# Moving half of the diffusion into the second search, and sharing the first search between VectorE and ScalarE

## The edit

ScalarE counts three of the eleven tiles in the first search; the passes and the emptying of TensorE's banks are one interleaved list on ScalarE. The products with the column half (`u2`) run after the second logits, beside the second search, with their banks emptied between ScalarE's passes there. The second-step product and the product with `hT` are summed in one PSUM group, so GpSimd adds 44 tiles in place of 66. SyncE's bias stores are interleaved with the stores of the transposed adjacency. The flags of a search are combined by two transposes on TensorE and a VectorE maximum in place of a GpSimd reduction. The first group of products no longer runs between the logits of the first step.

```diff
-MINE = (T, 7)
+MINE = (8, 7)
...
+        def rows_due(i, n, m):
+
+            passes = 2 * (T - MINE[0])
+            passed = 15 * (i * passes + 2 * n + m + 1)
+            return sum(sum(LENGTHS[:k + 1]) * passes <= passed for k in range(ROWS_DONE))
+
...
-            for b, (c0, cw) in enumerate(CHUNKS):
+            def store_bias(tiles):
...
+            for b, tiles in enumerate((range(0, 2), range(2, 4), range(4, 5))):
+                store_bias(tiles)
+                store_adjT(b)
+            store_bias(range(5, T))
...
-            for stage in range(6):
+            for stage in range(3):
                 for t in range(T):
                     pool.wait_ge(s_part, n + 1)
...
+            def diffuse(u, w):
+
+                for t in range(T):
+                    step_done(times_hT(bank(step_bank(), D, ROWS[t]), u[:, :, 1, :], t))
+                pe.wait_ge(*step_freed(steps_made[0] - 1))
+                for t in range(T):
+                    dst = bank(step_bank(), D, ROWS[t])
+                    for kd in range(KD):
+                        nc.tensor.matmul(dst, hT[:, kd, t * P:t * P + ROWS[t]], u[:, kd, 0, :], start=(kd == 0), stop=False)
+                    for k in range(T):
+                        last = nc.tensor.matmul(dst, adjT[0:ROWS[k], k, t * P:t * P + ROWS[t]], w[0:ROWS[k], k, :],
+                                                start=False, stop=(k == T - 1))
                     step_done(last)
...
+            diffuse(u1, v)
+            any_row(0)
             attention_step(0, h)
...
+            project_qk(1, xaT)
             logits(1)
+            diffuse(u2, v2)
+            any_row(1)
             attention_step(1, v)
...
+            rows_taken = 0
+            for i in range(FAST[0]):
+                act.wait_ge(s_cand[0], i + 1)
+                for n in range(T - MINE[0]):
+                    for m in range(2):
+                        share_pass(0, i, n, m)
+                        due = rows_due(i, n, m)
+                        for n_row in range(rows_taken, due):
+                            take_rows(n_row)
+                        rows_taken = due
+            for n_row in range(rows_taken, ROWS_DONE):
+                take_rows(n_row)
...
+            cols_taken = 0
+            for i in range(FAST[1]):
+                act.wait_ge(s_cand[1], i + 1)
+                for n in range(T - MINE[1]):
+                    for m in range(2):
+                        share_pass(1, i, n, m)
+                    if n % 2:
+                        due = min(2 * (cols_taken // 2 + 1), T) if cols_taken < T else cols_taken + 1
+                        for n_col in range(cols_taken, min(due, 2 * T)):
+                            take_cols(n_col)
+                        cols_taken = min(due, 2 * T)
+            for n_col in range(cols_taken, 2 * T):
+                take_cols(n_col)
             attention(1)
```

More of the change, by code:

```diff
@@ L100, in graph_layers @@
         v = slot_v[:, 0:T * D].rearrange("p (t d) -> p t d", t=T)
+        v2 = h
+        xaT = slot_h[:, 0:KD * N].rearrange("p (k n) -> p k n", k=KD)
         pT = slot_p[:, :].rearrange("p (s k n) -> p s k n", s=2, k=T)
@@ L109, in graph_layers @@
         side = slot_k[:, 0:2 * N].bitcast(fp16).rearrange("p (i s n) -> p i s n", i=2, s=2)
-        equal_sums = [slot[:, c0:c0 + N // 2].bitcast(fp16) for slot, c0 in ((slot_t, 0), (slot_u, 8 * D))]
+        equal_sums = [slot[:, c0:c0 + N // 2].bitcast(fp16) for slot, c0 in ((slot_r, 0), (slot_u, 8 * D))]
         u1 = slot_u[:, 0:4 * D].rearrange("p (k s d) -> p k s d", k=KD, s=STEPS)
@@ L276, in graph_layers @@
         s_cut_known, s_side = sem("cut_known"), sem("side_of_cut")
-        s_span, s_ratio, s_cand, s_excess = sem("span"), sem("ratio"), sem("cand"), sem("excess")
-        s_flags, s_flags_all = sem("flags"), sem("flags_all")
+        s_span, s_ratio = sem("span"), sem("ratio")
+        s_cand, s_excess = ([sem(f"{n}_step{i}") for i in range(STEPS)] for n in ("cand", "excess"))
+        s_flags, s_flags_tr = sem("flags"), sem("flags_transposed")
         s_x_final, s_hg = sem("x_final"), sem("hg")
@@ L293, in graph_layers @@
         TL, RL = T - 1, ROWS[-1]
-        DIFFUSED = 6 + 4 * T
-        L3_LOADS = 16 * (2 + 4 * KD + 5)
+        ROWS_DONE = 6 + 2 * T
+        XA_DONE = ROWS_DONE + T
+        U3_DONE = XA_DONE + T
+        V2_DONE = U3_DONE + T
+        COLS_DONE = V2_DONE + T
+        L3_LOADS = 16 * (2 + 4 * KD + 5)
+        LENGTHS = [11] * 6 + [1] * T + [6] * T
+        def rows_due(i, n, m):
+            passes = 2 * (T - MINE[0])
+            passed = 15 * (i * passes + 2 * n + m + 1)
+            return sum(sum(LENGTHS[:k + 1]) * passes <= passed for k in range(ROWS_DONE))
         KEEP, PART, BOTH = range(3)
-        kinds = [KEEP] * 6 + ([BOTH] * T + [PART] * T) * 2 + [KEEP] * T + [BOTH] * T + [PART] * T
+        kinds = [KEEP] * XA_DONE + [BOTH] * T + [KEEP] * T + [PART] * 2 * T
         def step_freed(n):
@@ L347, in _, with store_adjT @@
             sp.dma_start(beta_b, beta.partition_broadcast(P)).then_inc(s_gb_in, 16)
-            for b, (c0, cw) in enumerate(CHUNKS):
+            def store_bias(tiles):
+                for t in tiles:
+                    sp.wait_ge(s_bias, t + 1)
+                    sp.dma_start(bias_dram[t * P:t * P + ROWS[t], :],
+                                 bias_ring[t % 2][0:ROWS[t], :]).then_inc(s_bias_out[t % 2], 16)
+            def store_adjT(b):
+                c0, cw = CHUNKS[b]
                 sp.wait_ge(s_adjT_act, (6, 11, 17)[b])
@@ L368, in _ @@
             sp.dma_start(y_dram[TL * P:N, :], v[0:RL, TL, :]).then_inc(s_x_out, 16)
-            sp.wait_ge(s_step, DIFFUSED)
+            sp.wait_ge(s_x_out, 32)
+            sp.wait_ge(s_step, COLS_DONE)
+            for u in range(2):
+                sp.dma_start(stage_in[u], Wk[u * P:(u + 1) * P, :]).then_inc(s_stage[u], 16)
+            sp.dma_start(h[:, 0:TL, :], rows_of(y_dram, 0, TL)).then_inc(s_x_back, 16)
+            sp.dma_start(h[0:RL, TL, :], y_dram[TL * P:N, :]).then_inc(s_x_back, 16)
             sp.dma_start(bias[:, 0:TL, :], rows_of(bias_dram, 0, TL)).then_inc(s_adj_again, 16)
             sp.dma_start(bias[0:RL, TL, :], bias_dram[TL * P:N, :]).then_inc(s_adj_again, 16)
[L374 to L386, removed]
+            for u in range(2, 6):
+                sp.wait_ge(s_w_lo, u - 1)
                 w = (Wk, Wq, Wv)[u // KD]
@@ L459, in _ @@
             last.then_inc(s_ones, 1)
-            def any_row(s):
-                pool.wait_ge(s_flags, s + 1)
-                nc.gpsimd.partition_all_reduce(flags_all, flags, P, bass.bass_isa.ReduceOp.max).then_inc(s_flags_all, 1)
             for t in range(T):
@@ L483, in _ @@
             pool.wait_ge(s_beta, T)
+            for t in range(T):
+                pool.wait_ge(s_step_taken, 6 + T + t + 1)
+                nc.gpsimd.tensor_tensor(y[0:ROWS[t], t, :], y[0:ROWS[t], t, :], h[0:ROWS[t], t, :],
+                                        ALU.add).then_inc(s_y_add, 1)
             n = 0
-            for stage in range(6):
+            for stage in range(3):
                 for t in range(T):
                     pool.wait_ge(s_part, n + 1)
-                    if stage:
-                        pool.wait_ge(s_y_add, n - T + 1)
-                    nc.gpsimd.tensor_tensor(y[0:ROWS[t], t, :], (y if stage else h)[0:ROWS[t], t, :],
+                    pool.wait_ge(s_y_add, n + 1)
+                    nc.gpsimd.tensor_tensor(y[0:ROWS[t], t, :], y[0:ROWS[t], t, :],
                                             rings[0:ROWS[t], n % 4, :], ALU.add).then_inc(s_y_add, 1)
                     n += 1
-                    if stage == 5 and SPLIT_AFTER.get(t, POOL_UNITS) < POOL_UNITS:
+                    if stage == 2 and SPLIT_AFTER.get(t, POOL_UNITS) < POOL_UNITS:
                         u = SPLIT_AFTER[t]
@@ L499, in _ @@
                                                 ALU.subtract).then_inc(s_w_lo, 1)
[L500 to L503, removed]
             for t in range(T):
@@ L583, in _, with project_qk @@
             transpose_rows(1, h, s_h_rows, T)
-            def project_qk(s):
+            def project_qk(s, hT):
                 wait_hT(1 + s)
@@ L593, in project_qk, with logits @@
                         last.then_inc(s_proj, 1)
-            def logits(s, beside=None):
+            def logits(s):
                 pe.wait_ge(s_proj_taken, 6 * (s + 1))
@@ L608, in logits @@
                     last.then_inc(s_logit, 1)
-                    if beside:
-                        beside(t)
             steps_made = [0]
@@ L646, in attention_step, with any_row @@
                 product(T - 1)
[L648 to L656, removed]
+            def any_row(s):
+                pe.wait_ge(s_flags, s + 1)
+                for part in range(2):
+                    last = nc.tensor.transpose(bank(0)[0:1, part * P:(part + 1) * P], flags[:, part:part + 1], ident[:, :])
+                last.then_inc(s_flags_tr, 1)
```

(87 more changed lines are left out.)

## What the kernel has to compute

```python
h = relu(layernorm(x));  x = x + layer0(h, adj)
h = relu(layernorm(x));  x = x + layer1(h, adj, W1, W2, W3, U1, U2, U3, gamma, beta)   # the change is here
h = relu(layernorm(x));  x = x + layer2(h, adj, ...)        # 8 heads of attention, the larger half of the time
h = relu(layernorm(x));  x = x + layer3(h, adj, ...)

def layer1(X, S, ...):                       # X is 1354 x 256, S is 1354 x 1354, two steps
    S = S + eye(n)
    Rf = S / clip(S.sum(axis=1, keepdims=True), 1e-12)       # row half of the diffusion
    Rb = S / clip(S.sum(axis=0), 1e-12)[:, None]             # column half
    Xf = Xb = Xa = X;  Z = 0
    for s in range(2):
        A = adj_from_feats(Xa, W1, W2, W3)   # softmax of the logits over the fewest largest
                                             # entries of each row that hold 0.9 of the mass
        Xf = Rf @ Xf;  Xb = Rb @ Xb;  Xa = A @ Xa
        Z = Z + (Xf @ U1[s] + Xb @ U2[s] + Xa @ U3[s])
    Y = X + Z
    return layernorm(Y) * gamma + beta
```

## Baseline

| what | us |
|---|---|
| median of 3 runs | 1866.24 (1860.56 to 1868.79) |
| the profiled execution, its span | 1866.5, 1864.7 |
| first search, from its first candidate (171.1) to its result (378.3) | 207.2 |
| its 7 halvings (171.1 to 316.9) | 145.8 |
| one halving of the first search before GpSimd starts to add (171.14 to 189.70) | 18.56 |
| second search, from its first candidate (524.4) to the first side of the cut (718.3) | 193.9 |
| one halving of the second search (524.36 to 537.45) | 13.09 |
| one column group of the first product (11 matmuls of 591 ns) | 6.5 |
| TensorE in 516 to 718: busy, granted clock | 1.02, 0.50 |
| TensorE in 163 to 381: busy, granted clock | 186.26, 0.94 |

### Its profile

One profiled execution on the slowest core, in us unless ns is written; L12 is line 12 of the kernel. 1 busy time (PEld: TensorE's weight loads), 2 busy tenths in 40 slices (PEclk: granted clock), 3 DMA queues, 4 the chain that ended last, 5 costly groups with the idle time before them and its releaser, 6 DMA issues.

```text
span 1864.7 us, 24981 instructions
## 1 busy us (share of the span) xinstructions
PE 1506.7 (81%) x10081; PEld 1145.7 (61%) x10081; DVE 1203.7 (65%) x1998; ACT 787.2 (42%) x1191; POOL 210.6 (11%) x157
## 2 busy tenths in 40 slices
PE   5969999579800003768999999999999999998998
PEld 5833586467200002657686777868687786966787
DVE  3377999942479998985646556464655646466481
ACT  4724202064488803555434344343444444344220
POOL 3690425100100000330000000000000000000001
PEclk8989999789755555978999999999999999999999
DMA  8312000300100000110543525163452525378000
GB/s 314 122 77 70 1 0 1 152 6 30 46 0 0 0 0 0 46 51 1 103 70 70 102 34 113 31 110 58 84 89 49 103 36 104 53 159 184 1 4 27
DMA packets 269379, 116.69 MB, mean 63 GB/s; under 512 B 248614, under 2 KB 260376, under 8 KB 268500
## 3 DMA queue, kind: packets, MB, share of 16 engines
q1 hardware_dynamic: 269268, 115.14, 26.7%
HBM read 36.39 MB, written 17.44 MB: 29 GB/s over the span
## 4 chain that ended last, share of the span: by engine, by line
PE 71%; issue 16%; DVE 8%; ACT 3%; DMA 1%; POOL 0%; SPq 0%; DVEq 0%; POOLq 0%; ACTq 0%
PE psum L694 27%; PE psum L760 17%; PE psum L531 14%; PE psum L537 5%; PE psum L632 3%; PE psum L650 3%; DVE slot_u L1383 2%; DMA slot_b<-in_adj 1%; DVE slot_b L1398 1%; DVE slot_k L1385 1%; PE psum L640 1%; PE psum L606 1%; DVE slot_a L1213 1%; DVE small L1146 0%; DVE slot_r L1512 0%
## 5 line engine op out<-in xcount | busy, mean ns | idle before, releaser
L760 PE MATMUL psum<-slot_h,slot_p 128*128 128x256 f16 (+2 forms) x2904 | 330.5, 272 | 0.6 <-DVE slot_x L1521 0.6
L694 PE MATMUL psum<-slot_k,slot_v 128*128 128x512 f16 (+2 forms) x1584 | 318.0, 355 | 12.7 <-DVE slot_b L1512 6.9
L760 PEld LDWEIGHTS psum<-slot_h,slot_p 128*128 128x128 f16 (+2 forms) x2904 | 286.1, 99 | 35.2 <-DVE slot_x L1521 0.9
L640 PE MATMUL psum<-ident,slot_b 128*128 128x128 f32 (+3 forms) x242 | 37.4, 315 | 270.5 <-DVE slot_b L1398 270.5
L694 PEld LDWEIGHTS psum<-slot_k,slot_v 128*128 128x128 f16 (+1 forms) x1584 | 156.8, 99 | 156.3 <-DVE slot_b L1512 8.2
L1266 DVE SCALAR_TENSOR_TENSOR slot_p<-slot_b,small 128x1354 f32<-128x1354 f32 (+1 forms) x147 | 242.2, 1713 | 1.8 <-DVE small L1251 1.6
L1074 ACT ACTIVATE psum<-psum,small 128x1354 f32<-128x1354 f32 (+1 forms) x88 | 119.9, 1362 | 271.5 <-DVE small L1497 271.5
L640 PEld LDWEIGHTS psum<-ident,slot_b 128*128 128x128 f32 (+3 forms) x242 | 32.3, 165 | 275.9 <-DVE slot_b L1398 274.7
L694 PE MATMUL psum<-slot_t,slot_b 128*128 128x170 f16 x2304 | 175.6, 237 | 2.5 <-DVE slot_t L1464 2.5
L694 PEld LDWEIGHTS psum<-slot_t,slot_b 128*128 128x128 f16 x2304 | 173.1, 97 | 3.2 <-DVE slot_t L1464 2.8
L1493 DVE CUSTOM_DVE_ANT_0 psum<-psum,slot_a 128x1354 f32<-128x1354 f32 (+1 forms) x88 | 138.2, 1571 | 37.1 <-PE psum L694 37.1
(11 more groups left out here) (201 smaller groups left out, 2251.2 us busy)
## 6 DMA issues: line engine op xcount, KB each, us to landing
bias<-slot_u SPq DMA_DIRECT2D x10, 677.0 KB, 3.3
slot_a<-bias SPq DMA_DIRECT2D x1, 6770.0 KB
slot_b<-adj_transposed SPq DMA_DIRECT2D x10, 677.0 KB, 4.9
slot_b<-in_adj SPq DMA_DIRECT2D x2, 2708.0 KB, 15.5
adj_transposed<-slot_a SPq DMA_DIRECT2D x2, 2560.0 KB
slot_w<-in_L_gnn_Wout SPq DMA_DIRECT2D x8, 256.0 KB, 3.1
adj_transposed<-slot_a SPq DMA_DIRECT2D x1, 1650.0 KB
slot_u<-in_L_gnn_U SPq DMA_DIRECT2D x6, 256.0 KB, 4.3
```

The lines of the kernel that those rows point to most:

```text
L640: last = nc.tensor.transpose(bank(3 * (t % 2) + b)[0:ROWS[k], i * P:i * P + ROWS[t]], rows_b[0:ROWS[t], t, k * P:k * P + ROWS[k]], ident[0 ...
L694: last = nc.tensor.matmul(dst, lhs(pl), rhs(pr), start=(first and n == 0 and m == 0), stop=(final and n == len(pieces) - 1 and m == len(PA ...
L760: last = nc.tensor.matmul(dst, pT2[n % 2][0:ROWS[k], part, k, 0:ROWS[i]], vw[0:ROWS[k], other, k, :], start=(part == HI and k == 0 and oth ...
```

## Measured

Change in run time: -0.99%.

The kernel after took 1846.12 us (median of 4 runs, 1845.04 to 1847.47) against 1866.24 us: a ratio of 0.9901, 95% interval 0.9875 to 0.9927, or 20 us less. The forecast was 38 us less: 1846 lies inside its range of 1808 to 1852, but the gain is about half of the one forecast.

What follows compares the result with a forecast made beforehand. The prediction took layer 1 to be bound by VectorE in both searches. Its terms, -40 us in the first search, -8 ahead of it and +10 in the second, sum to -38 us: 1828 us, range 1808 to 1852.

Steps and rivals of the forecast that it cites:

- the sum's silence about the first attention step: Between first search and product with u3: the prediction named no term there; its sum of -38 us covers other stretches.
- First search, forecast -40: First search: VectorE's count passes fall from 77 to 56, seven halvings take 100 us against 145.8, 6 us allowed for ScalarE.
- Ahead of the first search, forecast -8: Before the first search: eleven small additions shrink from 15.2 to some 3 us; logits at a lower clock give back 3.
- Second search, forecast +10: Second search: +5 us from ScalarE's 22 takes of TensorE's banks, +5 us from products slow until the granted clock rises.
- The rival, a slower kernel of 1876 us through a clock that stays at 0.50 in both searches,: Both searches: ScalarE waits for products of 9.8 us, searches lengthen by about 15 and 33 us; chance of slower 0.04.

## Afterwards

### Why the forecast of 1828 us missed 1846

**The main cause of the measured outcome.** The change lets ScalarE count three of eleven tiles in the first search, moves half of the diffusion beside the second search, and shortens the wait of GpSimd's stores. It shortens the first search by 41 us and the start by 7, lengthens the second search by 8, and switches on work in the first attention step that the kernel before never ran: the marking of tied entries, behind a branch on the data, which lengthens that step by 18 us. With that marking left out of the first step the kernel took 1825.4 us (ratio 0.9785) and not 1846.1 (0.9901). So the net gain is 20 us, of the 41 that the kernel brings without that marking.

**The step that failed** is the sum's silence about the first attention step, where the softmax matrix A is applied to the features: it had no term for the 78.5 us between the first search and the product with the weights u3, so it put their change at nothing, and gave no reason. They became 96.4 us. The search hands that step a flag for ties, and the change gives three of eleven tiles to another engine with another formula. VectorE sums the entries above the candidate. ScalarE gets the mass at or below it, as half of (the sum of signs + 1354) times the candidate, less the sum of the excess. With the flag set, VectorE runs a scan (2.97 us) and one more pass (1.63 us) for every tile, also for tiles that have no such row; a tile takes 7.15 us where TensorE alone had set 5.96, and the first product begins 8.7 us later after the search.

That ScalarE's counts set the flag is shown: with all eleven tiles counted on VectorE and the rest of the change kept, no scan ran in the first step; with the flags combined by GpSimd as before, eleven did; with the flag taken from VectorE's eight tiles only, none did and the time was 1828.2 us; with ScalarE counting only the last tile, none did. Why its counts go wrong in a row of tile 8 or 9 stays open; no run looks at the counts themselves, and another fault in ScalarE's share isn't ruled out. What follows is argued and not shown: for a row whose mass lies in a few entries a high candidate makes both of its sums large, and their small difference, in single precision, may lose what decides between "more than 0.9" and "less". A count that errs near the goal would put the cut too low, and the check pass would then see too much mass and report a tie.

The second step runs the same marking in every kernel here, the kernel before too, and there ScalarE counts four tiles in all of them. Whether its counts set that flag as well, so that a like part of the time could be had there, no run tests.

**First search, forecast -40, measured -41.** Right, mechanism and size. The forecast let VectorE count three tiles fewer in each of 7 halvings, took most of GpSimd's adds out of the way, and allowed 6 us where ScalarE's emptying of TensorE's banks runs over. VectorE made 56 passes of 1653 ns for 77 of 1791. The 7 halvings went from 145.2 us (171.1 to 316.3; the forecast took 145.8) to 103.4 (164.1 to 267.5), where the forecast had 100 and the 6 allowed. The two parts can be told apart roughly: with all eleven tiles counted on VectorE and the rest of the change kept the halvings took 134.2 us, so 11 us come from the rest of the change, GpSimd's adds above all (11 of them fall there, 36 did before), and 31 from the count given away. VectorE waited for ScalarE once in all seven, 2.1 us. The rest of TensorE's products ended at 302, under the passes for the eight largest values.

**Ahead of the first search, forecast -8, measured -7.** The net is right, with some luck: both parts were put too small, and the errors cancel. (The forecast's own parts, 12 us from the additions of the diagonal less 3 in the logits, come to 9 and not to its 8.) The additions ended at 119.7 us and not at 133.1, 13.3 us sooner: they began 2.7 us sooner and shrank from 15.2 to 4.6 us. The Trainium skill, "SBUF — State Buffer", section SBUF: two separate sides, states that VectorE with two SBUF inputs and a GpSimd operation that reads SBUF share a port pair as an exclusive lock for a whole instruction. The rows agree: of the eleven additions with GpSimd at operations of 3.0 to 4.9 us the median took 0.28 us and the longest 3.99; with GpSimd at its short ones of 0.7 us the median took 0.28 us and the longest 0.81. The logits and what follows them up to the first search took 6.4 us more (119.7 to 164.1 for 133.1 to 171.1), not 3: the granted clock was 0.57 (128 to 164) against 0.88 before (128 to 171), and two tiles took 5.9 us against 4.8.

**Second search, forecast +10, measured +8.** The direction was right and the sum near, but the near sum is partly luck. The forecast had 5 us for ScalarE's emptying of banks in the middle of a halving and 5 us for its waits for TensorE's products at a low clock. The ten halvings took 138.1 us (493.1 to 631.2) and not 130.6 (524.4 to 654.9), 7.5 us more. Twelve of the 22 banks were emptied in the middle of a halving, at 0.37 us from start to start: 4.4 us, as forecast. ScalarE waited for TensorE once, 1.04 us at 541.5, and not 5: the granted clock was 0.59 in 510 to 530, but once the long products began it rose to 0.80 in the next 20 us and 1.00 after. The remaining 2.1 us I hadn't seen. The emptying at the end of a halving sits in ScalarE's gap, as forecast, but it releases an add on GpSimd just when VectorE runs its chain of small operations. In the timeline of the kernel after, first GpSimd, then VectorE:

```profile
548.05 0.76 POOL L503 TENSOR_TENSOR slot_x<-slot_x,slot_r 128x256 f32<-128x256 f32 x1 [4.83 <-ACT slot_r L946]
...
548.25 0.58 DVE L1335 TENSOR_TENSOR small<-small 128x11 f32<-128x11 f32 x1
```

That small operation takes 0.17 us undisturbed and 0.58 in five of the ten halvings. Such a halving costs 13.86 us where 13.09 had been: 0.37 for the emptying and 0.41 for this. The last 0.6 of the 8 us come behind the halvings, where two transposes on TensorE and a maximum now combine the flags.

**The rival, a slower kernel of 1876 us through a clock that stays at 0.50 in both searches,** didn't happen: TensorE's granted clock was 0.92 in the first search (164 to 268), and in the second it was 0.67 and 0.59 in the first two stretches of 20 us, then 0.80, and 1.00 in 550 to 590.

### What to carry to other kernels

When a count, a sum or a comparison moves to an engine that computes it by another formula, look for the branches that hang on its result, and price the side that the kernel before doesn't take. The profile before can't show it at that place, but the same branch in another stage can (here the second step, at 3.0 us for the scan and 1.7 for the pass, for each tile). After such a change count the instructions of each guarded group before reading any durations. A term that came out as forecast says nothing about the stretch beside it, so cut both traces at the same instructions from start to end.

### What the runs showed of the hardware that I hadn't expected

- With the first group of products taken out from between the logits, TensorE's granted clock there was 0.57 (128 to 164) and not 0.88, and the same two tiles of logits took 5.9 us in place of 4.8, though TensorE had less to do.
- A single add on GpSimd of 0.76 us stretched one 128x11 operation on VectorE from 0.17 to 0.58 us, on the path, in five of ten halvings.
- Combining two flags over 128 partitions was faster on GpSimd: from the start of the last flag to its cast 0.70 us with GpSimd's reduction (377.43 to 378.13, before) and 1.29 us with two transposes and a maximum (328.80 to 330.09, after). This part of the change costs 0.6 us in each search; with GpSimd's reduction put back the kernel took 1843.8 us in its one run, against 1846.1.
